# Merged gating and expert stage: logits with tokens on partitions, parts of the step at new places, input added by accumulating transposes

### What does this kernel compute?

```python
x = x + conv_ref(ln_c(x), ...)        # deformable 3x3 convolution, batch norm, relu
t = to_tokens(x)                      # 18432 tokens of 256 channels
t = t + ffn_ref(ln_t(t), ...)         # mixture of experts, 8 experts, top 2
...
def _moe(tokens, router_w, w1, b1, w2, b2):
    logits = tokens @ router_w.T
    probs = softmax(logits); rw, re = top_k(probs, 2); rw = rw / rw.sum(-1)
    out = tokens
    for e in range(8):
        h = gelu(tokens @ w1[e] + b1[e])
        out = out + combine[:, e:e + 1] * (h @ w2[e] + b2[e])
```

### Which lines change?

The input is no longer added by VectorE: each transpose of the convolution's part is followed by one of the input's part that accumulates in the same place of PSUM. The logits are made with a block of 128 tokens as the stationary operand and the router's 8 columns moving, so they come out with tokens on partitions; their copy and transposes are gone. On TensorE the rank goes from the end of one step to the start of the next, the transposes to channels to the end of quarter 0, and the router product behind the transposes of the next group. On ScalarE the exponential, the deviation and the tokens stand ahead of Gelu in their quarters. On VectorE the residual is ahead of the ranks' reading, and the listing of blocks goes from quarter 1 to quarter 2. The first block starts a step earlier (FIRST 8 for 9), with the conditions of listing and loading to match.

```diff
-FIRST = 9
+FIRST = 8
...
-                    groups = min(MGROUPS, (k + 8) // 2 + 1)
+                    groups = min(MGROUPS, (k + 9) // 2)
...
-                            sp.wait_ge(x1_done, s + 1)
+                            sp.wait_ge(x1_transposed, s + 1)
                             load_tokens(s + 2)
...
-                def logits_out(g):
-                    act.wait_ge(routed, g + 1)
-                    if g > 0:
-                        act.wait_ge(logits_done, g)
-                    nc.scalar.activation(lgT[:], lgT_ps, ACT.Copy).then_inc(lgT_ready, 1)
...
-                        if 0 <= n + 1 < HALF_BLOCKS:
-                            gelu(n + 1)
-                        if q == 0 and 1 <= s <= MGROUPS:
-                            tokens_out(s - 1)
-                        if q == 1 and 1 <= s <= MGROUPS:
-                            logits_out(s - 1)
-                        if q == 1 and s + 1 < MGROUPS:
-                            relu(s + 1)
                         if q == 2 and 1 <= s <= MGROUPS:
                             exps(s - 1)
                         if q == 2 and s < MGROUPS:
                             token_deviation(s)
                         if q == 3 and s < MGROUPS:
                             tokens(s)
+                        if 0 <= n + 1 < HALF_BLOCKS:
+                            gelu(n + 1)
+                        if q == 0 and 1 <= s <= MGROUPS:
+                            tokens_out(s - 1)
+                        if q == 1 and s + 1 < MGROUPS:
+                            relu(s + 1)
...
-                def add_x(g):
-                    dve.wait_ge(relu_done, g + 1)
-                    dve.wait_ge(x_in[g % 2], (g // 2 + 1) * 16)
-                    nc.vector.tensor_tensor(kept[g], kept[g], xx[:, g % 2], ALU.add).then_inc(x1_done, 1)
...
-                    nc.vector.tensor_tensor(crossed[:], ends[:], limit[:], ALU.is_gt).then_inc(dve_slots, 1)
+                    nc.vector.tensor_tensor(crossed[:], ends[:], limit[:], ALU.is_ge).then_inc(dve_slots, 1)
...
-                    first = max(0, 2 * g - EXPERTS)
+                    first = max(0, 2 * g + 1 - EXPERTS)
...
+                        if q == 0 and gating:
+                            residual(s - 1)
                         if q == 0 and placing:
                             read_ranks(s - 2)
-                        if q == 0 and gating:
-                            residual(s - 1)
-                        if q == 0 and entering:
-                            add_x(s)
...
-                        if q == 1 and placing:
+                        if q == 2 and placing:
                             list_blocks(s - 2)
-                        if q == 1 and s == MGROUPS + 1:
+                        if q == 2 and s == MGROUPS + 1:
                             list_open_blocks()
...
                 def x1_to_tokens(g):
-                    pe.wait_ge(x1_done, g + 1)
+                    pe.wait_ge(relu_done, g + 1)
+                    pe.wait_ge(x_in[g % 2], (g // 2 + 1) * 16)
                     if g > 0:
                         pe.wait_ge(base_done, g)
                     for t in range(MT):
                         for h in range(HALVES):
-                            last = nc.tensor.transpose(t1_ps[:, t, h * P:(h + 1) * P], kept[g][:, h, t * P:(t + 1) * P], ident[:])
+                            for n, part in enumerate((kept[g], xx[:, g % 2])):
+                                last = nc.tensor.matmul(t1_ps[:, t, h * P:(h + 1) * P], part[:, h, t * P:(t + 1) * P], ident[:],
+                                                        is_transpose=True, start=(n == 0), stop=(n == 1))
                     last.then_inc(x1_transposed, 1)
...
                 def route(g):
                     pe.wait_ge(tokT_ready, g + 1)
-                    for h in range(HALVES):
-                        last = nc.tensor.matmul(lgT_ps, rws[:, h], tokT[:, h], start=(h == 0), stop=(h == HALVES - 1))
-                    last.then_inc(routed, 1)
-
-                def logits_to_tokens(g):
-                    pe.wait_ge(lgT_ready, g + 1)
                     for t in range(MT):
-                        last = nc.tensor.transpose(lg_ps[:, t], lgT[:, t * P:(t + 1) * P], ident[0:EXPERTS, 0:EXPERTS])
+                        for h in range(HALVES):
+                            last = nc.tensor.matmul(lg_ps[:, t], tokT[:, h, t * P:(t + 1) * P], rws[:, h], start=(h == 0), stop=(h == HALVES - 1))
                     last.then_inc(logits_done, 1)
...
                         n = 4 * (s - FIRST) + q
-                        if q == 2 and 1 <= s <= MGROUPS:
-                            logits_to_tokens(s - 1)
                         if 0 <= n + 1 < HALF_BLOCKS:
                             first_layer(n + 1)
-                        if q == 0 and 1 <= s <= MGROUPS:
-                            tokens_to_channels(s - 1)
+                        if q == 0 and 2 <= s <= MGROUPS + 1:
+                            rank(s - 2)
+                        if q == 1 and s < MGROUPS:
+                            x1_to_tokens(s)
                         if q == 1 and 1 <= s <= MGROUPS:
                             route(s - 1)
-                        if q == 1 and s < MGROUPS:
-                            x1_to_tokens(s)
                         if 0 <= n + 2 < HALF_BLOCKS:
                             transpose_rows(n + 2)
                         if 0 <= n < HALF_BLOCKS:
                             second_layer(n)
-                        if q == 3 and 1 <= s <= MGROUPS:
-                            rank(s - 1)
+                        if q == 0 and 1 <= s <= MGROUPS:
+                            tokens_to_channels(s - 1)
```

More of the change, by code:

```diff
@@ L206, in build_metaformer @@
         tokT = sb("tokT", [P, HALVES, MG], F32, sm)
-        lgT = sb("lgT", [EXPERTS, MG], F32, sm)
         xrow = sb("xrow", [P, ROWBUF, HJ, ROW], F32, sm)
@@ L271, in build_metaformer @@
         t2_ps = banks[:, 6:8, :]
-        lgT_ps = banks[0:EXPERTS, 6, :]
         lg_ps = banks[:, 7, 0:MT * EXPERTS].rearrange("p (t e) -> p t e", e=EXPERTS)
@@ L320, in build_metaformer @@
         relu_done = sem("relu_done")
-        x1_done = sem("x1_done")
         x1_transposed = sem("x1_transposed")
@@ L331, in build_metaformer @@
         tokT_ready = sem("tokT_ready")
-        routed = sem("routed")
-        lgT_ready = sem("lgT_ready")
         logits_done = sem("logits_done")
@@ L674, in tokens_out @@
                     if g > 0:
-                        act.wait_ge(routed, g)
+                        act.wait_ge(logits_done, g)
                     nc.scalar.activation(tokT[:], t2_ps, ACT.Copy).then_inc(tokT_ready, 1)
-                def logits_out(g):
-                    act.wait_ge(routed, g + 1)
-                    if g > 0:
-                        act.wait_ge(logits_done, g)
-                    nc.scalar.activation(lgT[:], lgT_ps, ACT.Copy).then_inc(lgT_ready, 1)
                 def exps(g):
@@ L931, in _ @@
                 nc.vector.memset(filled[:], 0.0)
+                for s in range(2):
+                    dve.wait_ge(conv_out[s], 16 * (SENT // 2))
                 link3(nc.vector.tensor_copy(finished[:, 1], iota[:, 0]))
-                def add_x(g):
-                    dve.wait_ge(relu_done, g + 1)
-                    dve.wait_ge(x_in[g % 2], (g // 2 + 1) * 16)
-                    nc.vector.tensor_tensor(kept[g], kept[g], xx[:, g % 2], ALU.add).then_inc(x1_done, 1)
                 def statistics(g):
```

### Where does the old version spend its time?

The page is one execution under the profiler, slowest core; times in us unless marked ns, Lnnn a source line. Parts: engine busy times, 40 slices in busy tenths (PEclk is TensorE's granted clock), DMA queues, the critical chain, the costliest instruction groups (busy, mean ns, idle before and its releaser), DMA issues.

```text
span 3232.6 us, 50218 instructions
## 1 busy us (share of the span) xinstructions
PE 2802.8 (87%) x14192; PEld 2089.9 (65%) x14192; DVE 2623.9 (81%) x8220; ACT 1658.2 (51%) x3276; POOL 1817.1 (56%) x1908
## 2 busy tenths in 40 slices
PE   1999878899999999999999999955999999999955
PEld 1666556666666676667666766632677777778844
DVE  2667489999999999999999999967777777875556
ACT  0344355555555555555555555545555555542234
POOL 0000077777677777777777777724666767675410
PEclk9999989999999999999999999976999999999977
DMA  5666399999999999999999999944676777767789
GB/s 162 172 180 176 113 383 403 390 410 409 406 404 405 404 405 402 405 404 402 402 404 407 402 402 405 404 146 158 211 223 218 232 221 229 223 216 223 218 336 385
DMA packets 355853, 1010.22 MB, mean 313 GB/s; under 512 B 57004, under 2 KB 79276, under 8 KB 355468
## 3 DMA queue, kind: packets, MB, share of 16 engines
q0 software_dynamic: 215808, 759.59, 59.6%
q1 hardware_dynamic: 139788, 247.66, 24.9%
HBM read 859.65 MB, written 147.42 MB: 312 GB/s over the span
## 4 chain that ended last, share of the span: by engine, by line
DMA 31%; PE 28%; DVE 18%; issue 7%; ACT 7%; POOL 6%; SPq 2%; POOLq 0%; ACTq 0%; DVEq 0%
DMA patch<-patch_table,index 27%; DVE banks L880 9%; PE banks L1329 8%; PE banks L1341 6%; PE banks L1205 6%; DVE blend L880 5%; POOL patch L526 4%; DMA out_y<-res 3%; ACT banks L626 2%; PE banks L1294 2%; PE banks L1318 2%; ACT zsh L581 1%; POOL results L544 1%; PE banks L1288 1%; POOL patch_table L536 1%
## 5 line engine op out<-in xcount | busy, mean ns | idle before, releaser
L526 POOL DMA_INDIRECT patch<-patch_table,index x1296 | 1224.9, 945 | 881.9 <-DVE bnmv L892 404.8
L1259 PE MATMUL banks<-samp,wdcn 128*128 128x256 f32 x5184 | 1226.8, 380 | 0.0
L880 DVE SCALAR_TENSOR_TENSOR banks<-patch,weight,banks 128x256 f32<-128x256 f32 x2592 | 1116.9, 485 | 82.6 <-ACT banks L626 44.0
L1259 PEld LDWEIGHTS banks<-samp,wdcn 128*128 128x128 f32 x5184 | 935.4, 190 | 100.5
L626 ACT ACTIVATE banks<-patch,weight 128x256 f32<-128x256 f32 x1296 | 618.5, 478 | 680.5 <-DMA patch<-patch_table,index 493.4
L1246 PE MATMUL banks<-ident,blend 128*128 128x128 f32 x2592 | 479.9, 294 | 133.2 <-DVE blend L880 103.4
L880 DVE SCALAR_TENSOR_TENSOR blend<-patch,weight,banks 128x256 f32<-128x256 f32 x1296 | 562.3, 476 | 0.0
L1246 PEld LDWEIGHTS banks<-ident,blend 128*128 128x128 f32 x2592 | 262.4, 141 | 441.5 <-issue 337.4
L544 POOL DMA_INDIRECT results<-yrow,dest_i x320 | 315.6, 986 | 211.9 <-DVE yrow L1118 135.7
L633 ACT ACTIVATE samp<-banks 128x512 f32<-128x512 f32 x648 | 375.2, 579 | 37.6 <-PE banks L1259 37.2
L536 POOL DMA_INDIRECT patch_table<-tok,to_row x288 | 276.4, 960 | 174.3 <-DVE to_row L1053 88.7
(11 more groups left out here) (165 smaller groups left out, 2359.1 us busy)
## 6 DMA issues: line engine op xcount, KB each, us to landing
xrow<-patch_table SPq DMA_DIRECT2D x160, 258.0 KB
ygot<-results SPq DMA_DIRECT2D x72, 512.0 KB, 7.1
w2b<-in_experts SPq DMA_DIRECT2D x80, 384.0 KB, 3.6
patch_table<-xn SPq DMA_DIRECT2D x48, 576.0 KB, 3.4
patch<-patch_table,index POOLq DMA_INDIRECT x1296, 9.0
w1s<-in_experts SPq DMA_DIRECT2D x80, 256.0 KB, 3.3
xin<-in_x SPq DMA_DIRECT2D x48, 384.0 KB, 3.9
xx<-in_x SPq DMA_DIRECT2D x36, 512.0 KB, 6.4
```

What stands on the lines that cost most here:

```text
L526: pool.indirect_dma_start(patch[:, n % SLOTS, :], None, table[0:ENTRIES], bass.IndirectOffsetOnAxis(ap=index[:, tile, k:k + 1], axis=0),). ...
L880: ins = nc.vector.scalar_tensor_tensor(blend[:, t % 2, j] if c == CORNERS - 1 else acc, patch[:, n % SLOTS, c * C:(c + 1) * C], weight[:, ...
L1259: last = nc.tensor.matmul(cv_ps[g % 2][:, m], wdcn[:, h, k, m * P:(m + 1) * P], samp[:, t % 2, h], start=(k == 0 and h == 0 and m == 0), s ...
```

### How fast was the old version?

| | |
|---|---|
| time, median of 3 (lowest to highest) | 3233.59 us (3233.11 to 3234.31) |
| the profiled execution | 3234.43 us, span 3232.6 us |
| mean granted TensorE clock | 0.967 of full speed |
| busy: TensorE (PE), VectorE (DVE), ScalarE (ACT), GpSimd (POOL) | 2802.8, 2623.9, 1658.2, 1817.1 us |
| DMA | 1010.22 MB, mean 313 GB/s |

### What happened to the run time?

New time over old: 0.9837, so faster.

| | before | after |
|---|---|---|
| median (lowest to highest) | 3233.95 us (3233.11 to 3235.5) | 3180.63 us (3179.68 to 3185.03) |
| span of the profiled execution | 3232.6 us | 3179.5 us |
| mean granted TensorE clock | 0.967 | 0.962 |
| busy PE, DVE, ACT, POOL | 2802.8, 2623.9, 1658.2, 1817.1 us | 2801.7, 2575.3, 1639.0, 1811.0 us |

The ratio is 0.9837 with a 95% interval of 0.982 to 0.9854: 53 us faster, while TensorE, the fullest engine, does the same busy time. What went is time in which it waited.

A forecast was written before the change was run, and what follows sets the result against it. TensorE's work plus two waits was taken to set the mixed step. Mixed steps -2 us, one expert step fewer -17, gating steps -16 and +11, together -24, gave 3210 us, range 3188 to 3238.

The forecast's parts named there:

- a mixed step is TensorE's work and two waits: Mixed steps, 22.36 us: waits of 0.86 (chosen experts) and 0.96 us (first layer) mostly go, leaving 0.4, so 21.5 us.
- TensorE's work grows by 0.6 us a step: Mixed steps: net extra TensorE work of 0.6 us, from 20.54 to 21.1 us busy.
- transposes +1.0: TensorE, each mixed step: eight more transposes for the input, about 1.0 us.
- product +0.02: Router product on TensorE: 16 passes of 8 columns at 0.12 us, 1.9 in all, replace a form of 1.88 us.
- -0.4 for the logits' transposes: TensorE, each mixed step: the logits' own transposes go, saving 0.4 us.
- GpSimd is close behind: Mixed steps: GpSimd's 16 transfers, 15.67 us busy and about 0.3 us apart, take some 20.5 us.
- one step with blocks alone fewer, -17 us: Merged stage: one of 13 steps with experts alone goes, 220/13, -17 us.
- go from nine to eight, -16 us: Steps with gating alone, 160 us for nine: one fewer, -16 us.
- get 1.4 us longer each, +11: Gating steps: doubled transposes ahead of the router product in a chain of waits add about 1.4 us each, +11.
- the low clock was taken for granted: Gating steps: a clock of 0.66 over the nine; the doubled transposes' 1.4 us each was put at low clock.
- The feared other side: Mixed steps: delayed Gelu starves the second layer by over 1.5 us, 23.2 us a step, 3258 us; slower had 0.13.

### Why was the prediction right on the direction and wrong on the size?

The main cause of the 53 us is the new places of the parts in the step, not the new arithmetic. With the new places (the earlier first block among them) and the old arithmetic the kernel took 3185.6 us, 52 less than the 3237.5 of the kernel before beside it; with the new arithmetic in the old places 3257.5 us, 20 more. In the new places the two pieces of arithmetic nearly cancel: the new form of the logits gained 17 us, the accumulated input lost 12 to 15.

Of the two places that were put back alone, the rank's is the larger: it gave up 39 of the 53 us (3223.0 us, beside 3237.5 before), the listing's 21 (3201.3 us, beside 3234.0). With the rank back, a mixed step (a group of tokens and two blocks) took 22.6 us, more than the 22.35 of before, and TensorE waited 1.59 us for the choice of experts instead of 0.86. The order on ScalarE, the residual's place and the new order of TensorE's transposes and router product were not put back by themselves, so their shares stay open.

Point by point:

- Said: a mixed step is TensorE's work and two waits, 0.86 and 0.96 us, which would nearly go, leaving 0.4. Right: one wait of 0.35 us was left, and no other over 0.1 us showed in that step's chain.
- Said: TensorE's work grows by 0.6 us a step, from transposes +1.0 and product +0.02 with -0.4 for the logits' transposes. Mis-sized: +0.72 and -0.46, so +0.26. The rows that were used are spans of overlapping matmuls, with their tails (1.09 us for eight transposes that held the chain 1.03, and 0.75 us for six passes of 27 columns); sixteen transposes took 0.72 us more than the eight had, and a pass of 8 columns 0.106 us where 0.12 was put. With the rank's passes at 0.19 us instead of 0.36, a mixed step came to 21.03 us, not 21.5: 13 us over 28 steps.
- Said: GpSimd is close behind, at some 20.5 us a step. Its transfers stood 1.27 us apart, 20.3 us for sixteen, and no kernel's median mixed step came under it: the shortest, with the addition back on VectorE, was 20.63 us.
- Said: one step with blocks alone fewer, -17 us, and one mixed more. With the first block a step later the kernel took 3185.1 us; by its trace that is 5 us slower, where this way of counting gives 10, and the times of the two kernels overlap. So this term is not shown to be more than 5 us.
- Said: the gating steps (a group of tokens and no block yet) go from nine to eight, -16 us, but get 1.4 us longer each, +11, since the doubled transposes stand in their chain: -5 us. This is the step that failed. The opening, from the convolution's end to the first second layer, lost 28 us, and a gating step fell from 15.6 to 14.0 us instead of growing. With nine gating steps kept, the opening was still 16.4 us shorter than before; the step that went was 11.9 us more. (The -16 is one step's measured 15.6 us; the 160 us that were read for nine steps would give 18, and 11 us of them are still the convolution.) Only what was put into the chain was counted, and not what left it: the copies of the transposed tokens and of the logits (1.03 and 0.59 us), the next group's relu (1.41), the exponential's table load (1.28), the deviation behind its own load (1.6 in all) and half of the product. What came in was more than the 1.4 us too: the transposes hold 2.70 us of the chain.
- What freed the chain were arithmetic and places together: a gating step took 16.1 us with the arithmetic alone and 15.0 to 16.4 with the places alone. With the logits' copy kept, relu and table loads stayed in the chain behind it; with the old places, the product and the transposes behind it took 3.58 and 3.52 us at the low clock.
- A table load took 1.28 us, and the exponential began 0.02 us behind it. The Trainium skill, "ScalarE: Activation LUTs", section "What ACT_TABLE_LOAD costs", gives about 1283 ns for the load and a further 1380 ns of drain for every switch. The trace agrees with the load and shows no such drain.
- In that same step the low clock was taken for granted. The product took 3.60 us at 0.50 there before; in the kernel after it took 1.70 at a clock of 1.00, behind 4.6 us of transposes without a gap, in which the clock rose. With the new arithmetic in the old places it took 3.58 us at 0.50, behind a wait of 1.11 us. A missing gap alone doesn't raise the clock: there the product and the transposes behind it ran 7.1 us without one, all at 0.50. What does was not isolated.
- The feared other side, a Gelu that comes late behind exponential and deviation and starves the second layer, did not come about: in 565 us of mixed steps of the kernel after, TensorE waited once for the Gelu, for 0.3 us.

The misses were all on one side: 13 us in the mixed steps and 23 in the opening, less 5 that the blocks kept outside the mixed steps and 2 of a later end of the convolution, are the 29 us between 3210 and 3181.

The change was not all gain: with the addition on VectorE again the kernel took 3168.9 us, 12 less than the whole change, or 15 by the ratios to the kernel before beside each. Accumulating the input took 1.22 us a step off VectorE, which has room, and put 0.88 us on TensorE, which sets the step.

### What carries over to other kernels?

When a part moves, write down the chain of waits of each kind of step anew, with what leaves it as well as what comes in; a part that leaves the chain in the short steps can be worth more than one that leaves it in the long ones. An engine that takes its instructions in order should get those that wait for another engine's long chain a quarter or a step later, behind work that is ready; then what stood ahead of the awaited part (here the listing) has room too. Where one engine is full, work should not be moved to it, even if it removes an instruction elsewhere: here 0.88 us on TensorE for 1.22 us on VectorE was a loss.

### What did the runs show of the hardware?

A float32 product with 128 stationary and 8 moving columns costs about its weight load: 16 passes took 1.69 us at full clock, 106 ns each, though only 8 columns move, and in a window of 1.70 us over them weights were being loaded for 1.59. The Trainium skill, "TensorE: Matmul & The Clock Gate", section "LDWEIGHTS (loading the stationary operand)", has columns divided by 1.2 in ns, 107 for 128; the trace agrees at the full clock. At the lower of the two levels, a granted clock of 0.50, the same passes took 3.58 us, 224 ns each, so the measured cost is twice that there.

Accumulating float32 transposes cost the same as plain ones: 16 took 1.75 us and 8 plain ones 0.87, 109 ns each, at full clock. In a gating step the clock rose in the midst of them, and they went from 0.21 us apart to 0.11. Behind a wait of 1.16 us TensorE had done nothing but transposes for 3.7 us when it rose, and for 4.1 us in the step before.
